# Attention on one core: three full units of each pair of heads weighed in 32 bits, low halves against 65 columns

**Profile.** How to read it: one execution, slowest core, us unless ns; L and a number is a source line. 1 busy time by engine, 2 the same in 40 slices (tenths; PEclk the granted TensorE clock), 3 DMA queues, 4 the chain that set the end, 5 groups by cost and what they waited for, 6 DMA issues and landing times.

```text
span 1632.4 us, 39644 instructions
## 1 busy us (share of the span) xinstructions
PE 1498.4 (92%) x13829; PEld 990.5 (61%) x13844; DVE 1288.5 (79%) x2327; ACT 1046.2 (64%) x2136; POOL 1308.3 (80%) x892
## 2 busy tenths in 40 slices
PE   4989968999999999997998995999999999999896
PEld 2445535777777777775444552777777777777342
DVE  4447866888888888894987885888888888887597
ACT  4664655878788778776112564788788788787210
POOL 4664657999999999997653664999999999999563
PEclk9999988999999999998999997999999999999899
DMA  6005863111111201201895874111111111110597
GB/s 204 1 1 110 178 117 65 40 28 40 40 27 28 52 17 37 45 10 27 168 189 133 165 157 93 28 40 40 27 40 40 27 37 43 26 28 2 125 186 155
DMA packets 225621, 114.93 MB, mean 70 GB/s; under 512 B 193201, under 2 KB 193713, under 8 KB 225457
## 3 DMA queue, kind: packets, MB, share of 16 engines
q1 hardware_dynamic: 220864, 104.42, 30.8%
q10 hardware_dynamic: 4608, 8.39, 1.5%
HBM read 58.11 MB, written 8.54 MB: 41 GB/s over the span
## 4 chain that ended last, share of the span: by engine, by line
PE 59%; issue 12%; DVE 10%; POOL 4%; DMA 4%; ACT 2%; SPq 2%; DVEq 1%; ACTq 0%; POOLq 0%
PE ps L1317 23%; PE ps L1290 11%; PE ps L1293 11%; PE ps L1259 10%; DVE work L1048 5%; POOL work L585 2%; PE ps L1356 2%; SPq L447 2%; DVE work L1076 1%; DMA work<-work 1%; DMA tab<-bias_table 1%; POOL work L602 1%; DVE denom L1073 1%; DMA tab<-in_x 1%; ACT qo L755 1%
## 5 line engine op out<-in xcount | busy, mean ns | idle before, releaser
L572 POOL TENSOR_TENSOR work<-work 128x1024 f16<-128x1024 f32 (+2 forms) x576 | 978.0, 1731 | 54.6 <-ACT work L739 51.9
L1048 DVE SCALAR_TENSOR_TENSOR work<-ps,tab 128x1024 f32<-128x1024 f32 (+3 forms) x640 | 669.0, 1060 | 167.2 <-PE ps L1293 135.9
L739 ACT ACTIVATE work<-work 128x1024 f32<-128x1024 f32 (+3 forms) x640 | 578.0, 923 | 224.9 <-DVE work L1048 220.2
L1317 PEld LDWEIGHTS ps<-vals,work 128*128 128x128 bf16 (+1 forms) x8704 | 545.3, 98 | 115.8 <-POOL work L572 2.4
L1317 PE MATMUL ps<-vals,work 128*128 128x129 f16 x8704 | 600.5, 221 | 2.0 <-POOL work L572 1.8
L1290 PE MATMUL ps<-qo,kT 128*128 128x512 f16 (+3 forms) x1280 | 345.9, 352 | 37.7 <-DVE work L1048 22.8
L1293 PE MATMUL ps<-qo,kT 128*128 128x512 f16 (+3 forms) x1280 | 343.7, 350 | 0.0
L1293 PEld LDWEIGHTS ps<-qo,kT 128*128 128x128 f16 x1280 | 123.6, 99 | 118.9 <-issue 5.5
L1356 PE MATMUL ps<-wout,work 128*128 128x512 f16 x768 | 175.4, 387 | 15.6 <-DMA work<-work 15.6
L1259 PE MATMUL ps<-wq,tab 128*128 128x512 f16 x768 | 176.7, 380 | 0.4
L1356 PEld LDWEIGHTS ps<-wout,work 128*128 128x128 f16 x768 | 76.2, 99 | 109.9 <-DMA work<-work 16.2
(11 more groups left out here) (133 smaller groups left out, 1257.8 us busy)
## 6 DMA issues: line engine op xcount, KB each, us to landing
tab<-bias_table SPq DMA_DIRECT2D x64, 512.0 KB, 4.7
tab<-in_x SPq DMA_DIRECT2D x64, 256.0 KB, 3.2
out_x<-work ACTq DMA_DIRECT2D x32, 256.0 KB, 2.4
work<-in_L_cond_Wq SPq DMA_DIRECT2D x1, 2048.0 KB, 9.5
work<-in_L_cond_Wout SPq DMA_DIRECT2D x2, 1024.0 KB, 10.3
qo<-in_L_cond_w SPq DMA_DIRECT2D x1, 1024.0 KB, 7.1
work<-work SPq DMA_TRANSPOSE x64, 4.3
qo<-in_L_cond_b SPq DMA_DIRECT2D x2, 256.0 KB, 5.4
```

Of the source, the lines that this page charges most:

```text
L572: pool.tensor_tensor(low[:, k % LRING, :, c0:512], probs[:, r, :, c0:512], high[:, r, :, c0:512], ALU.subtract).then_inc(low_pool, 1)
L739: act.activation(probs[:, k % RING, :, c0:512], probs[:, k % RING, :, c0:512], ACT.Exp).then_inc(expd, 1)
L1048: dve.scalar_tensor_tensor(out=probs[:, k % RING, :, c0:512], in0=ps[:, 2 * (k % 2):2 * (k % 2) + 2, c0:512], scalar=SCORE, in1=tab[:, :, ...
L1317: last = pe.matmul(ps[:, sum_bank(i, q), (t % SUMS) * VS:(t % SUMS + 1) * VS], parts[:, rings[part], e, s * P:(s + 1) * P], vals[:, j, :], ...
```

**Old kernel.**

| what | value |
|---|---|
| time, median of 3 | 1629.78 us (1629.4 to 1634.19) |
| the profiled execution | 1634.16 us, span 1632.4 us |
| busy over the span | PE 92%, GpSimd 80%, VectorE 79%, ScalarE 64% |
| busy in 60 us of attention (420 to 480 us) | PE 58.97, PEld 43.61, VectorE 51.25, ScalarE 48.37, GpSimd 58.60 |
| granted TensorE clock in that stretch | 1.00 |
| GpSimd's subtraction L572, all forms | shortest 604, median 1888, longest 2930 ns |
| VectorE's subtraction L1059, all forms | shortest 415, median 1216, longest 2993 ns |
| waits, 300 to 660 us | TensorE's weight loads for VectorE's bias addition 12.2 us, GpSimd for ScalarE's exponential 9.3 us |

**Reference program.**

```python
sim = jnp.einsum('bhid,bjd->bhij', q, k) * SCALE
sim = sim + attn_bias
sim = jnp.where(causal, neg, sim)
attn = jax.nn.softmax(sim, axis=-1)
out = jnp.einsum('bhij,bjd->bhid', attn, v)
out = out.transpose(0, 2, 1, 3).reshape(b, n, HEADS * DIM_HEAD)
return ln(out @ Wout, g_out)
```

**Modification.** Units with key tile 3 of blocks 3, 2 and 1 (three full ones a pair) are weighed whole: the 32-bit probabilities are the stationary operand and 65 columns of 32-bit values (value, one) move. They need no low half. For all other units the low half meets 65 columns (value high, ones) and no longer the value's low part. All low halves are made on GpSimd. The values' layout becomes high, ones, low. The drain of a bank has two additions in place of three, and the reciprocal reads the partial sum. The score products stay.

```diff
-DVE_LOW = (7, 11, 22, 27)
-POOL_LOW = tuple(k for k in range(NU) if k not in DVE_LOW)
+WHOLE_KEYS = (3,)
+WHOLE = tuple(k for k, (i, j) in enumerate(UNITS) if j in WHOLE_KEYS and j < 4 * i)
+POOL_LOW = tuple(k for k in range(NU) if k not in WHOLE)
...
+                    if t in WHOLE_KEYS:
+                        at = vals_w[:, WHOLE_KEYS.index(t), :]
+                        act.activation(at[:, 0:DH], ps[:, 7, 2 * P:2 * P + DH], ACT.Copy, scale=mask_r[:, g:g + 1]
+                                       ).then_inc(b_vw, 1)
+                        act.activation(at[:, DH:VW], mask_r[:, g:g + 1], ACT.Copy, scale=WSCALE).then_inc(b_vw, 1)
...
-                def low_part(hp, k):
-                    n = (b * HP + hp) * NU + k
-                    i, j, c0 = unit(k)
-                    r = k % RING
-                    dve.wait_ge(expd, n + 1)
-                    dve.wait_ge(pv_done, n + 1 + RING - LRING)
-                    dve.tensor_tensor(low[:, k % LRING, :, c0:512], probs[:, r, :, c0:512], high[:, r, :, c0:512],
-                                      ALU.subtract).then_inc(low_dve, 1)
...
-                    dve.tensor_tensor(denom[:, i % 2, t0:t0 + n], acc[:, :, 2 * DH],
-                                      null_tmp[:, i % 2, t0:t0 + n, DH], ALU.add).then_inc(o_den, 1)
-                    dve.wait_ge(o_added, 3 * m + q + 6)
-                    dve.tensor_tensor(o_part[:, 0:n, :], acc[:, :, DH:2 * DH],
-                                      null_tmp[:, i % 2, t0:t0 + n, 0:DH], ALU.add).then_inc(o_low, 1)
+                    part = o_part[:, t0:t0 + n, :]
+                    dve.wait_ge(o_rec, m + 1)
+                    dve.wait_ge(o_added, 3 * m + q + 4)
+                    dve.tensor_tensor(part, acc[:, :, 0:VW], null_tmp[:, i % 2, t0:t0 + n, :], ALU.add).then_inc(o_part_in, 1)
+                    dve.wait_ge(o_part_in, 3 * m + q + 1)
+                    dve.tensor_tensor(o_sum[:, i % 2, t0:t0 + n, :], acc[:, :, VW:VS], part[:, :, 0:DH], ALU.add
+                                      ).then_inc(o_added, 1)
                     if q == 2:
-                        dve.wait_ge(o_den, 3 * m + 3)
-                        dve.reciprocal(rec[:, i % 2, :], denom[:, i % 2, :]).then_inc(o_rec, 1)
-                    dve.wait_ge(o_low, 3 * m + q + 1)
-                    dve.tensor_tensor(o_sum[:, i % 2, t0:t0 + n, :], acc[:, :, 0:DH], o_part[:, 0:n, :],
-                                      ALU.add).then_inc(o_added, 1)
+                        dve.reciprocal(rec[:, i % 2, :], o_part[:, :, DH]).then_inc(o_rec, 1)
...
                     pe.wait_ge(expd, n + 1)
+                    if k in WHOLE:
+                        for t in tiles:
+                            last = pe.matmul(
+                                ps[:, sum_bank(i, q), (t % SUMS) * VS:(t % SUMS) * VS + VW],
+                                probs[:, rings[0], t % 2, (t // 2) * P:(t // 2 + 1) * P],
+                                vals_w[:, WHOLE_KEYS.index(j), :], start=False, stop=False, skip_group_check=True)
+                        if q == 2:
+                            last.then_inc(pv_done, 1)
+                        return
                     for part, parts in enumerate((high, low)):
...
+                            w = (VS, VW)[part]
                             last = pe.matmul(
-                                ps[:, sum_bank(i, q), (t % SUMS) * VS:(t % SUMS + 1) * VS],
-                                parts[:, rings[part], e, s * P:(s + 1) * P], vals[:, j, :],
+                                ps[:, sum_bank(i, q), (t % SUMS) * VS:(t % SUMS) * VS + w],
+                                parts[:, rings[part], e, s * P:(s + 1) * P], vals[:, j, 0:w],
```

More of the change, by code:

```diff
@@ L68 @@
 LRING = 8
-WORK = 16912
+WORK = 16928
 OUT_AT = 4096
@@ L171, in build @@
         vals = sb("vals", [P, NT, VS], F16)
+        vals_w = sb("vals_w", [P, len(WHOLE_KEYS), VW], F32)
         p_null = sb("p_null", [P, NT, H], F32)
@@ L220, in build @@
         null_tmp = carve(work, 2, 8 * VW).rearrange("p u (t d) -> p u t d", t=8)
-        o_part = carve(work, SUMS, DH)
+        o_part = carve(work, 8, VW)
         o_sum = carve(work, 2, 8 * DH).rearrange("p u (t d) -> p u t d", t=8)
@@ L235, in build @@
         rinv = sb("rinv", [P, 2, H + 1], F32)
-        denom = sb("denom", [P, 2, 8], F32)
         rec = sb("rec", [P, 2, 8], F32)
@@ L328, in build @@
             "b_qn", "b_kn", "b_hi", "b_khi", "b_lo", "b_klo", "b_turned", "b_cd", "b_snd", "b_pn"))
[L329 to L332, removed]
+        tab_ld, scored, biased, expd, pv_done, summed, null_ready, o_part_in, o_added, o_rec, o_stored = (
+            sem(n) for n in ("tab_ld", "scored", "biased", "expd", "pv_done", "summed", "null_ready", "o_part_in",
+                             "o_added", "o_rec", "o_stored"))
+        low_pool, b_vh, b_vl, b_vw = (sem(n) for n in ("low_pool", "b_vh", "b_vl", "b_vw"))
         c_Td, c_yTd = ([sem(f"{n}{u}") for u in range(2)] for n in ("c_Td", "c_yTd"))
@@ L751, in store_o @@
                     m = (b * HP + hp) * NB + turn(i)
-                    act.wait_ge(o_rec, m + 1)
+                    act.wait_ge(o_rec, m + 2)
                     act.wait_ge(o_added, 3 * m + 3 + 6)
@@ L808, in _ @@
             for s, n in ((b_xn, 2), (b_qn, 2), (b_ss, 1),
-                         (b_vl, 1), (b_snd, 2), (b_rinv, 2), (biased, CB), (o_added, 6), (c_y1, 2), (c_fin, 2),
+                         (b_vl, 1), (b_snd, 2), (b_rinv, 2), (biased, CB), (o_added, 6), (o_rec, 1), (c_y1, 2), (c_fin, 2),
                          (c_zn, 2), (c_as, 2), (c_yq, 1)):
@@ L959, in ones @@
                     if t == 0:
-                        dve.tensor_scalar(vals[:, :, 2 * DH:VS].rearrange("p t o -> p (t o)"),
+                        dve.tensor_scalar(vals[:, :, DH:VW].rearrange("p t o -> p (t o)"),
                                           mask_r[:, b * NT:(b + 1) * NT], WSCALE, None, ALU.mult).then_inc(ones_set, 1)
@@ L1030, in b_values @@
                     dve.wait_ge(b_vh, g + 1 + 1)
-                    dve.scalar_tensor_tensor(out=vals[:, t, DH:2 * DH], in0=v,
+                    dve.scalar_tensor_tensor(out=vals[:, t, VW:VS], in0=v,
                                              scalar=mask_r[:, g:g + 1],
@@ L1091, in heads @@
                         bias(hp, k)
-                        if k - 2 in DVE_LOW:
-                            low_part(hp, k - 2)
-                assert max(DVE_LOW) + 2 < NU
                 def attend():
@@ L1309, in weigh @@
                     pe.wait_ge(expd, n + 1)
+                    if k in WHOLE:
[7 more added lines that the diff above has]
+                        return
                     for part, parts in enumerate((high, low)):
-                        if part and k in DVE_LOW:
-                            pe.wait_ge(low_dve, (b * HP + hp) * len(DVE_LOW) + DVE_LOW.index(k) + 1)
-                        elif part:
+                        if part:
                             pe.wait_ge(low_pool, (b * HP + hp) * len(POOL_LOW) + POOL_LOW.index(k) + 1)
@@ L1339, in attend @@
                     pe.wait_ge(ones_set, b + 1)
+                    pe.wait_ge(b_vw, 2 * len(WHOLE_KEYS) * (b + 1))
                     pe.wait_ge(b_pn, b + 1)
```

**After the run.** New time over old: 0.9748, so faster.

The changed kernel takes 1589.64 us (1586.78 to 1590.64) against 1631.68 us for the kernel before in the same comparison: a ratio of 0.9748, 95% interval 0.9736 to 0.976, 2.5% faster. The forecast was 1588 us.

A forecast was written before the change was run, and what follows sets the result against it. Attention was taken as bounded by nearly full TensorE and GpSimd; both fall some 2.6 us a pair, times sixteen 42 us off, other stages unchanged. It predicted 1588 us, 8 times in 10 between 1570 and 1620, faster 0.82.

The forecast's parts named there:

- both bounds: In attention, the busy times of GpSimd and TensorE per pair of heads both fall by some 2.6 us.
- GpSimd, forecast -2.7 us a pair: In attention, GpSimd keeps 25 full units a pair, gains one narrow one (+0.6 us) and regains 3.3 us from collisions.
- The reading of a median of 1.89 us under a mean of 2.02 as a collision: GpSimd's full subtractions collide with VectorE's own; without VectorE's, 25 x 0.13 = 3.3 us a pair come back.
- The price of a 65-column product: TensorE's 248 low-half products a pair fall from 57 to an estimated 35 ns each, -5.5 us.
- that of a whole one: TensorE's 24 whole 32-bit products a pair, estimated at 240 ns in a stream, replace 48 at 57 ns: +3.0 us.
- TensorE's stalls on VectorE at the diagonals: They shrink, as VectorE loses some 5.5 us of subtractions and three small denominator additions per block; no size given.
- The gain on TensorE's work: In attention, cheaper low-half products (-5.5 us) and whole products (+3.0 us) net -2.5 us a pair.
- The feared side: Narrow products stay near 57 ns, 32-bit ones cost 333: TensorE +5.3 us a pair less 2 of stalls, about 1680 us; slower 0.12.

**Why the prediction was right.**

The main cause of the 2.5% is that two nearly full engines were relieved together, TensorE of products and GpSimd of collisions with VectorE. The low halves meet 65 columns in place of 129, and their products fell from 57 to 30 ns, 6.7 us of a pair of heads. The three units weighed in 32 bits take 2.5 of that back (220 ns a product in place of two at 57). TensorE's work went from 60.4 to 56.3 us in a pair that went from 62.75 to 59.97 us. What let it be seen is that VectorE's subtractions left. With the low halves against 65 columns and the drain in two additions, but no unit weighed whole and VectorE subtracting as before, the kernel took 1630.5 us, no gain at all. With three units weighed whole and VectorE's subtractions gone, but 129 columns against the low halves, it took 1657.5 us, 1.7% slower than before. Only both together give 1589.6 us.

- The forecast said that both bounds, GpSimd's and TensorE's, fall by about 2.6 us a pair, 42 us in sixteen. The pair fell by 2.78 us and the median by 42.0.
- GpSimd, forecast -2.7 us a pair: 3.3 back from collisions with VectorE's subtraction, 0.6 for one more narrow one. Its busy time fell from 61.1 to 58.4, -2.7. The reading of a median of 1.89 us under a mean of 2.02 as a collision was right: after the change the mean is 1.898 and the longest 1.911 us. In the changed kernel, a VectorE subtraction added for each of the three units brought cases of 2.91 us on GpSimd back, and a repeated bias addition at nearly the same place brought none. The Trainium skill, SBUF — State Buffer, section Who interferes with whom, says that a VectorE instruction with two inputs in SBUF contends with a GpSimd instruction that reads SBUF, and that one with at most one input in SBUF, outside the modes that use both ports, doesn't. The trace agrees: GpSimd's mean is 1931 ns beside the subtraction and 1897 beside the bias addition.
- The price of a 65-column product was estimated at 35 ns and is 30; that of a whole one at 240 and is 220. TensorE's work fell by 4.1 us a pair, not 2.5. The Trainium skill, TensorE: Matmul & The Clock Gate, section Back-to-back issue gap, gives columns / 2.4 + 2.5 ns as the gap of an isolated product at the full clock, by which 65 columns would be an estimate of 29.6 ns; the trace agrees with 30. For products of 128 columns in a stream with their weight loads the same section has 81 ns, and there the measurement decides: 129 columns take 57 ns in this stream.
- The step that failed is that TensorE's stalls on VectorE at the diagonals would shrink. They grew, from 2.1 to 3.1 us a pair. The reason given, VectorE's lighter load, was sound by itself: with 129 columns against the low halves again and all else as in the changed kernel, a full unit takes TensorE 1.78 us as before the change, and the stalls are 1.5 us a pair. What the step left out is that a faster TensorE comes back sooner for the next scores. A full unit takes it 1.56 us where it took 1.78. Where a drain stands between two of VectorE's bias additions, these start 1.76 to 1.80 us apart (1.86 before), and TensorE stands. The rows show two such bias additions of VectorE before the change (L1048), two after it (L1055), and TensorE's stop of 0.58 us for the first of the latter:

```profile
447.81 1.21 DVE L1048 SCALAR_TENSOR_TENSOR work<-ps,tab 128x1024 f32<-128x1024 f32 x1
449.67 2.35 DVE L1048 SCALAR_TENSOR_TENSOR work<-ps,tab 128x1024 f32<-128x1024 f32 x2
...
440.64 1.21 DVE L1055 SCALAR_TENSOR_TENSOR work<-ps,tab 128x1024 f32<-128x1024 f32 x1
441.91 0.61 PE L1283 MATMUL ps<-qo,kT 128*128 128x512 f16 x2 [0.58 <-DVE work L1055]
442.44 2.36 DVE L1055 SCALAR_TENSOR_TENSOR work<-ps,tab 128x1024 f32<-128x1024 f32 x2
```

- Part of the close hit is luck. The gain on TensorE's work was put 1.6 us too low, and its stalls grew by 1 us where less was forecast; the two errors nearly cancel.
- The two limits were taken as one. With three units' low halves neither made nor weighed, the same load on GpSimd and 3.9 us less on TensorE, a pair takes 58.31 us with GpSimd busy without a gap. So the changed kernel, at 59.97, is held by TensorE and its waits for VectorE, with GpSimd's floor 1.7 us below.
- The feared side (a narrow product bound at 57 ns, a whole one at 333) didn't come. The 333 ns were the busy time of one product by itself, which isn't the distance between products in a stream: two score products are busy for 0.60 us after a wait and follow each other in 0.43 us a pair in the stream.
- The drain's two additions are worth about 0.3%: with three again the kernel takes 1593.5 us.

What stays open: the parts don't add, and how much each would give in another order isn't known. The 65 columns with the drain left in three additions, and whole units on other keys, weren't run. Nor is it shown why, with the 65 columns and VectorE subtracting as before, VectorE's subtraction is held for long (7.85 us) in every other pair only.

**What to carry to other kernels.**

When two engines are within a few per cent of each other, price a change on each of them, and expect that a half of it alone can give nothing or lose, as both halves did here. Ask also what a faster engine will then wait for. An engine busy 80% of the time can have no room at all where another waits for it: here a further VectorE operation of 1.21 us, placed right before the one that TensorE waits for, cost 0.8 us at the end. Be wary of splitting an elementwise operation with two SBUF operands between VectorE and a GpSimd that is kept full. In this kernel it was better to let TensorE take the work, even at 220 ns a product in place of two at 57, but only after the narrower columns had made room there.

**What the runs showed of the hardware.**

- VectorE's subtraction of two SBUF operands can be held for as long as GpSimd goes from one subtraction to the next without a gap: 7.85 us in place of 1.22, ending 1.08 us after GpSimd's last. The Trainium skill, SBUF — State Buffer, section Summary: rules for kernel authors, says that the second to issue blocks until the first finishes. Here the measurement decides: it stayed blocked through GpSimd's subtraction of 1.89 us and those behind it (four lie in the stretch). In other cases both are stretched: up to 2.92 us on VectorE and 2.91 us on GpSimd.
- A stretch in which TensorE stood for 6.4 us has a granted clock of 0.94 over its 60 us; right behind the stop it was 0.50 (1.2 GHz) for 4 us, and sixteen products that take 0.86 us before it took 1.51. After stops of 2.2 us it fell in some cases (0.66 over 4 us) and stayed at 1.00 (2.4 GHz) in others. In the attention of the changed kernel TensorE never stood longer than 0.7 us for VectorE, and the clock was 1.00.
- 32-bit products of 65 columns run at 220 ns each in a stream of eight, and one of 64 columns by itself is busy for 333 ns. Their weight loads show 192 ns in each of two records. A 16-bit product of 65 columns takes 30 ns, so the number of columns alone doesn't set the price of the 32-bit one.
